# Two attention stages regrouped on TensorE: long blocks of one stationary shape in the first, row tiles in the second

## The edit

In attention A the order of blocks on TensorE is new. Scores of a quad, wide and late, stand in one block, weighing in one block (quad 0 still has a transposing block inside it), and full width work (projections, transposes) is put together between them. The late scores of quad 0 join those of its pairs in the same banks, with one exp. The late scores of quad 3 and the ends are one block too. The sums of squared keys use all 128 rows with a weight of 0.5. The spins around the pairs are gone, and queries of quads 2 and 3 are projected earlier; the raw copy is now that of quad 3. One of the copies of transposed queries moves from ScalarE to VectorE, that of the transposed ends from VectorE to ScalarE; the last transposed heads go to two banks, and the two engines that copy them no longer wait for one another. In stage B each row tile has its own statistics, power on GpSimd, normalization, transpose, key and query projection. In the last experts stage the shared expert's square and down projection come one place earlier.

```diff
 JOBS = [("pair", 0), ("pair", 1), ("late", 0), ("even", 1), ("odd", 1), ("late", 1), ("even", 2), ("odd", 2), ("late", 2),
-        ("even", 3), ("odd", 3), ("ends", 0), ("late", 3)]
-JOB_SIMS = [1, 2, 3, 4, 4, 5, 6, 6, 7, 8, 8, 9, 10]
+        ("even", 3), ("odd", 3), ("late", 3), ("ends", 0)]
+JOB_SIMS = [1, 2, 2, 3, 3, 4, 5, 5, 6, 7, 7, 8, 8]
 RING = 4
-LONG_FIRST = (1, 0)
-
-
-
-SPINS_START, SPINS_ROWS, SPINS_COPY, SPINS_PAIR, SPINS_X, SPINS_HOP, SPINS_NORM, SPINS_EXP = 17, 1, 0, 2, 3, 3, 3, 5
-SPINS_LATE, SPINS_MEANS, SPINS_GATES, SPINS_DOWN = 14, 4, 3, 4
+LAST_ORDER = (1, 0)
+
+
+
+SPINS_START, SPINS_ROWS, SPINS_COPY, SPINS_PAIR, SPINS_X, SPINS_HOP, SPINS_NORM = 17, 1, 0, 2, 3, 3, 3
+SPINS_LATE, SPINS_TILE, SPINS_SIM, SPINS_MEANS, SPINS_GATES, SPINS_DOWN = 14, 2, 5, 4, 3, 4
...
-        ksq = sb("ksq", [DH, BLOCKS * P])
+        ksq = sb("ksq", [P, BLOCKS * P])
...
-        ones = sb("ones", [P, P])
+        halves_of = sb("halves_of", [P, P])
...
+        b_rows = [ring[0][:, 0:P], two[:, 0, 0:P]]
+        b_queries = [tr[:, 0:P], ring[0][:, 0:P]]
+        b_keys = [ring[1][:, 0:P], two[:, 1, 0:P]]
         b_sims = [ring[3][:, 0:P], yb[:, 0:SEQ]]
-        b_queries = [tr[:, 0:P], ring[0][:, 0:P]]
         y_banks = [(ring[0][:, 0:P], ring[3][:, 0:P])] + [(tr[:, 0:P], yb[:, 0:P])] * 3
         up_banks = [two[:, 0], two[:, 1], ring[2], ring[3], two[:, 0], two[:, 1]]
         row_banks = [ring[0], ring[3]]
         pair_banks, pairT_banks = [ring[1][:, 0:SEQ], ring[2][:, 0:SEQ]], [ring[3], tr]
-        q_banks = [None, two[:, 1], yb, yb]
+        heads_banks, last_heads = [yb, tr], [(tr, 0), (yb, 0)]
+        q_banks = [None, two[:, 1], yb, two[:, 0]]
...
-            for j in range(3):
-                mask(j)
+            mask(0)
             query_norms(2)
+            mask(1)
+            mask(2)
+            query_norms(3)
             pool.wait_ge(s_ld_wq[2], 16)
             pool.dma_start(half[:], half_in).then_inc(s_ld_half, 16)
-            mask(3)
-            mask(4)
-            query_norms(3)
-            mask(5)
-            for j in range(6, len(JOBS)):
+            for j in range(3, len(JOBS)):
...
-            norm_rstd(2)
+            pool.wait_ge(s_b_ve0, 1)
+            nc.gpsimd.tensor_tensor(rstd[:, 0:1], ve[:, 0:1], neghalf[:, 0:1], ALU.pow).then_inc(s_b_rstd0, 1)
+            pool.wait_ge(s_ve, 2)
+            nc.gpsimd.tensor_tensor(rstd[:, 1:2], ve[:, 1:2], neghalf[:, 0:1], ALU.pow).then_inc(s_rstd, 1)
             norm_rstd(3)
-            last_experts(LONG_FIRST)
+            last_experts(LAST_ORDER)
...
+            def query_taken(g):
+                dve.wait_ge(s_qT_psum, g)
+                nc.vector.tensor_copy(qT[:, 2 * g:2 * g + 2], tr.rearrange("p (j q) -> p j q", j=2)).then_inc(s_qT, 1)
+
             def raw_taken():
-                dve.wait_ge(s_q_psum, 2)
-                nc.vector.tensor_copy(q_raw[:], q_banks[2]).then_inc(s_q_raw, 1)
+                dve.wait_ge(s_q_psum, 3)
+                nc.vector.tensor_copy(q_raw[:], q_banks[3]).then_inc(s_q_raw, 1)
...
             query_squares(2)
+            query_taken(1)
             raw_taken()
-            heads_normed(0)
             queries_scaled(2)
             query_sums(3)
             query_squares(3)
             queries_scaled(3)
+            heads_normed(0)
             heads_normed(1)
             heads_take(0)
             dve.wait_ge(s_ld_late, 16)
             ts(ebias_half[:].rearrange("p t e -> p (t e)"), lt("ebias"), 0.5, None, ALU.add).then_inc(s_ebias, 1)
             heads_normed(2)
             heads_take(1)
+            heads_take(2)
             ends_normed()
-            heads_take(2)
-            ends_take()
             heads_normed(3)
             heads_take(3)
...
             dve.wait_ge(s_y_psum[0], 2)
             nc.vector.bn_stats(stats[:, 0, :], y_banks[1][0]).then_inc(s_bn, 1)
+            dve.wait_ge(s_bn, 2 * TILES + 1)
+            nc.vector.bn_aggr(mv[:, 0, :], stats[:, 0, :]).then_inc(s_b_mv, 1)
+            dve.wait_ge(s_b_mv, 1)
+            ts(ve[:, 0:1], mv[:, 0, 1:2], LN_EPS, None, ALU.add).then_inc(s_b_ve0, 1)
             dve.wait_ge(s_y_psum[1], 2)
-            dve.wait_ge(s_x[1], 2)
             nc.vector.bn_stats(stats[:, 1, :], y_banks[1][1]).then_inc(s_bn, 1)
-            norm_moments(2)
-            norm_centre(2)
-            norm_apply(2)
+            dve.wait_ge(s_bn, 2 * TILES + 2)
+            nc.vector.bn_aggr(mv[:, 1, :], stats[:, 1, :]).then_inc(s_mv, 1)
+            dve.wait_ge(s_mv, 3)
+            ts(ve[:, 1:2], mv[:, 1, 1:2], LN_EPS, None, ALU.add).then_inc(s_ve, 1)
+
+            def b_normed(t):
+                dve.wait_ge(s_b_rstd0, 1) if t == 0 else dve.wait_ge(s_rstd, 2)
+                dve.wait_ge(s_x[t], 2)
+                ts(normed[:, t], x[:, t], mv[:, t, 0:1], rstd[:, t:t + 1], ALU.subtract, ALU.mult).then_inc(s_normed[t], 1)
+
+            def b_key(t):
+                dve.wait_ge(s_b_k_psum, t + 1)
+                ts(kTb[:, t * P:(t + 1) * P], b_keys[t], hd("bk"), -CAUSAL_SCALE, ALU.add, ALU.mult).then_inc(s_b_kT, 1)
+
+            b_normed(0)
+            b_normed(1)
             dve.wait_ge(s_b_tT_psum, 2)
-            nc.vector.tensor_copy(tT[:, P:], ring[3][:, 0:P]).then_inc(s_b_tT_dve, 1)
-            dve.wait_ge(s_b_k_psum, 1)
-
-            ts(kTb[:], ring[1][:, 0:SEQ], hd("bk"), -CAUSAL_SCALE, ALU.add, ALU.mult).then_inc(s_b_kT, 1)
-            for i, t in enumerate(LONG_FIRST):
+            nc.vector.tensor_copy(tT[:, P:], b_rows[1]).then_inc(s_b_tT_dve, 1)
+            b_key(0)
+            b_key(1)
+            for i, t in enumerate(LAST_ORDER):
...
-                src = score_banks[(JOB_SIMS[j] - 1) % 2]
                 act.wait_ge(s_sim, JOB_SIMS[j])
                 if kind == "pair":
-                    activate(p0[:, g], src[:, :, 0:MAIN], ACT.Exp, bias=shift[:], scale=krn[:, 0:1]).then_inc(s_exp, 1)
+                    activate(p0[:, g], score_banks[g][:, :, 0:MAIN], ACT.Exp, bias=shift[:], scale=krn[:, 0:1]).then_inc(s_exp, 1)
+                elif kind == "late" and g == 0:
+                    activate(p1[:, 0:2].rearrange("p c s q -> p (c s) q"), banks[:, 0:4, SEQ:SEQ + P], ACT.Exp, bias=shift[:],
+                             scale=krn[:, 1:2]).then_inc(s_exp, 1)
...
+            query_square(2)
             exps(0)
             exps(1)
-            query_square(2)
             exps(2)
-            query_taken(1)
             query_square(3)
             exps(3)
             exps(4)
+            exps(5)
             query_taken(2)
-            exps(5)
-            exps(6)
-            exps(7)
+            for j in range(6, 9):
+                exps(j)
             query_taken(3)
-            for j in range(8, len(JOBS)):
+            for j in range(9, len(JOBS)):
                 exps(j)
 
-            act.wait_ge(s_oT_psum, QUADS)
-            act.wait_ge(s_oT, QUADS)
-            nc.scalar.copy(oT[:, PAIRS - 1, 0:MAIN], tr[:, MAIN:2 * MAIN]).then_inc(s_oT_act, 1)
+            act.wait_ge(s_oT_ends_psum, 1)
+            for s in range(2):
+                own = slice(s * DH, (s + 1) * DH)
+                got = ring[2][0:DH, s * PAIRS * ENDS:(s + 1) * PAIRS * ENDS].rearrange("p (c q) -> p c q", q=ENDS)
+                last = nc.scalar.copy(oT[own, :, MAIN:], got)
+            last.then_inc(s_oT_ends, 1)
+            act.wait_ge(s_oT_psum, QUADS + 1)
+            nc.scalar.copy(oT[:, PAIRS - 1, 0:MAIN], yb[:, 0:MAIN]).then_inc(s_oT_act, 1)
...
-            take_second(1)
-            act.wait_ge(s_bn, 2 * TILES + 1)
-            nc.scalar.copy(x[:, 0], y_banks[1][0]).then_inc(s_x[0], 1)
+            for t in range(TILES):
+                act.wait_ge(s_y_psum[t], 2)
+                act.wait_ge(s_bn, 2 * TILES + t + 1)
+                nc.scalar.copy(x[:, t], y_banks[1][t]).then_inc(s_x[t], 1)
+
+            def b_query(t):
+                act.wait_ge(s_b_q_psum, t + 1)
+                activate(qTb[:, t * P:(t + 1) * P], b_queries[t], ACT.Identity, bias=hd("bq")).then_inc(s_b_qT, 1)
+
             act.wait_ge(s_b_tT_psum, 1)
-            nc.scalar.copy(tT[:, 0:P], yb[:, 0:P]).then_inc(s_b_tT_act, 1)
-            for i, t in enumerate(LONG_FIRST):
-                act.wait_ge(s_b_q_psum, i + 1)
-                activate(qTb[:, t * P:(t + 1) * P], b_queries[t], ACT.Identity, bias=hd("bq")).then_inc(s_b_qT, 1)
-            for i, t in enumerate(LONG_FIRST):
+            nc.scalar.copy(tT[:, 0:P], b_rows[0]).then_inc(s_b_tT_act, 1)
+            b_query(0)
+            b_query(1)
+            for i, t in enumerate(LAST_ORDER):
...
                 act.wait_ge(s_l_up_shared, 1)
                 activate(sr4[:], ring[1][:, 0:SEQ + P], ACT.Relu).then_inc(s_l_relu_shared, 1)
+                act.wait_ge(s_l_relu_shared, 1)
+                activate(sq4[:], sr4[:], ACT.Square).then_inc(s_l_sq_shared, 1)
                 act.wait_ge(s_l_up, 5)
                 activate(hl[:, 4], up_banks[4][:], ACT.Relu).then_inc(s_l_relu, 1)
```

(154 more changed lines are left out.)

27 lines of the change are left out of this document (12 added, 15 removed).

## The program it belongs to

```python
def attn_a(x):                      # 16 heads of 64, one K and V for all heads
    k, v = split(x @ Wkv)           # two learned null keys and values are put ahead
    q = heads(layer_norm(x, gamma) @ Wq)
    q, k = l2norm(q) * q_scale, l2norm(k) * k_scale
    sim = einsum('bhid,bjd->bhij', q, k) * 8.0
    sim = where(causal_mask (the first 64 rows see the first 64 columns freely), -max, sim)
    out = einsum('bhij,bjd->bhid', softmax(sim), v)
    return out @ Wout
def attn_b(x):                      # one head of 128
    Q, K, V = x @ Wq.T + bq, x @ Wk.T + bk, x @ Wv.T + bv
    return softmax(where(causal, Q @ K.T / sqrt(128), -inf)) @ V
def ffn(x):                         # 8 experts, top 2, hidden 176, squared relu, and a shared expert
    ...
x = x + attn_a(ln(x)); x = x + ffn(ln(x)); x = x + attn_b(ln(x)); x = x + ffn(ln(x))
```

## Where the time went without the edit

| | |
|---|---|
| time, median of 3 (lowest to highest) | 70.48 us (70.32 to 70.64) |
| profiled execution: its time, and its span on the slowest core | 70.59 us, 68.9 us |
| spans of the 8 cores | 67.9 to 68.9 us |
| PE busy | 62.0 us, 90% |
| DVE / ACT / POOL busy | 56% / 47% / 38% |
| share of the chain that ended last: PE / DVE / POOL / DMA / ACT | 73 / 6 / 5 / 5 / 4% |
| PE busy from 14 to 18, 18 to 22, 22 to 26, 26 to 30 and 30 to 34 us | 4.00, 3.51, 3.83, 4.00, 4.00 us of 4 each |
| PE busy from 48 to 52 us (stage B) | 3.08 us of 4 |
| granted TensorE clock | 1.00 in all of these stretches |

### One profiled run, no edit

The page is one execution under the profiler, slowest core; times in us unless marked ns, Lnnn a source line. Parts: engine busy times, 40 slices in busy tenths (PEclk is TensorE's granted clock), DMA queues, the critical chain, the costliest instruction groups (busy, mean ns, idle before and its releaser), DMA issues.

```text
span 68.9 us, 1685 instructions; the slowest of 8 cores (67.9 to 68.9 us)
## 1 busy us (share of the span) xinstructions
PE 62.0 (90%) x636; PEld 48.7 (71%) x636; DVE 38.4 (56%) x140; ACT 32.7 (47%) x72; POOL 26.1 (38%) x59
## 2 busy tenths in 40 slices
PE   3985999999997989999999989999958999999950
PEld 2743769568776968988799767689926877777830
DVE  0057656248085129065462886998653529799820
ACT  2602464478239294970002324485212445699720
POOL 5604097945937965439400087100030001460000
PEclk9999999999999999999999999999999999999999
DMA  0641798000005994011011111000000000000002
GB/s 0 149 120 37 170 278 336 22 0 10 0 0 66 166 190 87 10 29 37 11 28 22 26 29 37 20 10 0 0 0 0 0 0 0 0 10 0 0 0 76
DMA packets 3944, 3.40 MB, mean 49 GB/s; under 512 B 2272, under 2 KB 3424, under 8 KB 3936
## 3 DMA queue, kind: packets, MB, share of 16 engines
q1 hardware_dynamic: 3504, 2.37, 12.5%
q0 software_dynamic: 144, 0.85, 7.3%
q10 hardware_dynamic: 288, 0.07, 0.4%
HBM read 3.62 MB, written 0.13 MB: 54 GB/s over the span
## 4 chain that ended last, share of the span: by engine, by line
PE 73%; DVE 6%; POOL 5%; DMA 5%; ACT 4%; issue 2%; DVEq 0%; POOLq 0%
PE banks L915 60%; DMA x_sb<-in_x 5%; PE banks L1078 3%; PE banks L1211 3%; POOL rn L320 2%; ACT p L792 2%; PE banks L986 2%; POOL rstd L312 1%; POOL rstd L308 1%; DVE qn L500 1%; PE banks L1346 1%; PE banks L1117 1%; PE banks L974 1%; PE banks L1310 1%; PE banks L1272 1%
## 5 line engine op out<-in xcount | busy, mean ns | idle before, releaser
L915 PE MATMUL banks<-idle 128*128 128x256 bf16 x65 | 11.0, 311 | 1.1 <-DVE idle L431 1.1
L308 POOL TENSOR_TENSOR rstd<-ve,neghalf 128x2 f32<-128x2 f32 x3 | 2.1, 699 | 20.1 <-DVE ve L416 20.1
L915 PEld LDWEIGHTS banks<-idle 128*128 128x128 bf16 x65 | 7.2, 114 | 2.5 <-DVE idle L431 1.1
L915 PE MATMUL banks<-qT,kT 64*128 64x254 f32 (+3 forms) x76 | 7.6, 325 | 0.0
L915 PE MATMUL banks<-vals,p 128*64 128x65 f32 x192 | 7.2, 226 | 0.3 <-POOL p L337 0.3
L915 PEld LDWEIGHTS banks<-vals,p 128*64 128x64 f32 x192 | 6.3, 137 | 1.5 <-issue 1.3
L915 PEld LDWEIGHTS banks<-qT,kT 64*128 64x128 f32 (+1 forms) x76 | 5.6, 181 | 1.5 <-issue 1.0
L337 POOL TENSOR_SCALAR_AFFINE_SELECT p<-p 128x128 f32<-128x128 f32 (+1 forms) x16 | 4.3, 293 | 4.3 <-ACT p L792 3.0
L792 ACT ACTIVATE p<-banks,shift,krn 128x508 f32<-128x508 f32 x6 | 4.3, 772 | 3.3 <-PE banks L915 3.3
L320 POOL TENSOR_TENSOR rn<-ss,neghalf 128x8 f32<-128x8 f32 x3 | 4.9, 1647 | 0.1
L915 PE MATMUL banks<-wq,xgT 128*128 128x256 f32 (+1 forms) x20 | 4.7, 357 | 0.0
(11 more groups left out here) (202 smaller groups left out, 131.1 us busy)
## 6 DMA issues: line engine op xcount, KB each, us to landing
half<-in_half POOLq DMA_DIRECT2D x1, 832.0 KB, 8.5
wout<-in_wout SPq DMA_DIRECT2D x1, 512.0 KB, 6.4
late<-in_late SPq DMA_DIRECT2D x1, 396.0 KB, 7.0
wdn<-half SPq DMA_DIRECT2D x24, 16.0 KB, 1.8
wq<-in_wq SPq DMA_DIRECT2D x2, 128.0 KB, 3.8
wq<-in_wq SPq DMA_DIRECT2D x1, 256.0 KB, 4.5
x_sb<-in_x SPq DMA_DIRECT2D x1, 128.0 KB, 3.3
kvw<-in_kvw SPq DMA_DIRECT2D x1, 128.0 KB, 4.1
```

What stands on the lines that cost most here:

```text
L308: nc.gpsimd.tensor_tensor(rstd[:], ve[:], neghalf[:, 0:TILES], ALU.pow).then_inc(s_rstd, 1)
L915: return nc.tensor.matmul(out_, lhsT, rhs, start=start, stop=stop, skip_group_check=True)
```

## Expected

TensorE was taken to bound the kernel from 14 to 34 us. Gains of 1.0 + 0.5 + 0.1 + 0.3 = 1.9 us, less 0.3 us of returning waits, took 70.48 to 68.9 us, between 67.9 and 70.2.

## Measured

The edit saved 4.0% of the run time.

| | before | after |
|---|---|---|
| time, median (lowest to highest) | 70.48 us (70.32 to 70.64) | 67.50 us (67.37 to 67.89) |
| ratio to the runs of before beside it, 95% interval | | 0.9595 (0.9569 to 0.9621) |
| median span of the 8 cores | 68.10 us | 65.45 us |
| PE busy | 62.0 us, 90% | 60.8 us, 92% |

The kernel is 4.05% faster, about 2.9 us.

What follows compares the result with a forecast made beforehand.

Steps and rivals of the forecast that it cites:

- the changes of shape: Attention A on TensorE: 9 to 11 fewer switches of stationary shape at 0.10 us each, about 1.0 us gained.
- the old waits: Attention A, transposes of queries: waits should mostly go, as next quad's scores and weighing cover norms and masks; 0.5 us gained.
- the spins: Attention A: the two spins go, but where they stood was a wait that real work now fills; 0.1 us gained.
- stage B: First statistics to first scores, 4.24 us before: tile 0 runs ahead, narrower key projections and copies help; 0.3 us gained.
- The 0.3 us that would come back: Allowance against the gains: some of the saved time returns as waits on exps, masks or banks, 0.3 us.
- The strongest way to the other side: Long blocks feed ScalarE and GpSimd in bursts; TensorE waits 0.4 to 0.6 us per quad; 71.0 us; slower had chance 0.08.
- the prediction's doubt: Stage B: GpSimd's two powers of up to 0.73 us, one after the other, give most of the lead back for tile 1.

## Review

### Why the prediction was wrong

**What set the outcome.** The new order of TensorE in attention A: fewer changes of the stationary shape, and the waits it lets go. Of the 3.15 us that the trace shows, attention A has 2.38, stage B 0.67 and the last experts 0.10 us. In attention A, the changes of stationary shape fell from 30 to 19 by the timelines; the instructions are the same but for two spins. The price of one change was measured by 12 small matmuls of the full shape put either inside blocks of scores and weighing or beside blocks of their own shape: with the same instructions and 24 changes more, the stretch from the first scores to the gate sums went from 25.57 to 28.66 us, 0.129 us for each change. 11 of them are 1.42 us, the largest single part. The Trainium skill, "TensorEngine Tiling (Array Packing)", under "Tiling Modes", says that changing the tiling mode, not just the tile, drains TensorE; the trace agrees, since each such change cost time and, at the four changes inside the first quad's scores, the weight loads waited 0.33 us for nothing that another engine did.

**The step that failed: the sizes in the sum.** The mechanism was right, but every gain was taken too small: the changes of shape at 1.0 us for 1.42, the old waits at 0.5 for 0.86, the spins at 0.1 for 0.22, stage B at 0.3 for 0.67, and the last experts at nothing for 0.10 us. The largest misses are the price of a change of shape, stage B and the waits.

**Changes of shape: 0.10 us each was taken, 0.129 us came.** The prediction took 0.10 us from two blocks of weighing, 32 instructions in 1.14 us and 16 in 0.62 us, and 9 to 11 changes, together 1.0 us. The count was right at its upper end. The block of 32 was a poor choice: it stands ahead of a projection and took 0.06 us more to the next start than the same 32 instructions later in attention A, 1.08 us. With that block and the one of 16 behind it, 0.61 us, the same sum gives 0.14 us. Scores that take turns with projections cost more still: 16 score and 4 projection instructions took 3.16 us in turns, and after the change 1.50 us for the scores in one block and 0.48 + 0.53 us for the projections. Cost of this step: 0.4 us.

**Waits that go: 0.5 us was taken, 0.86 us went.** By the starts of blocks on one core, the waits at the transposes of quads 2 and 3 and at the weighing of quad 1 cost 0.26 + 0.24 + 0.36 us. The wait of 0.20 us in the profile before stands for 0.26 us by the starts, and the wait at the weighing was not in the prediction's reading.

**Spins: 0.1 us was taken, 0.22 us came.** The two spins held TensorE from 11.93 to 12.15 us, and the projections that stand there now had to be done in any case, so all 0.22 us were gained.

**The 0.3 us that would come back: 0.27 us came, by luck.** In the changed kernel the second quad's scores wait 0.11 us for an exp, and the weighing ahead of the third quad's scores takes 1.24 us in place of 1.08. No row stood behind the 0.3 us, and the waits that could have come are larger. With two projections of the kernel before moved ahead of the first scores, and nothing else, it became 0.8 us slower: the late scores waited 0.53 us for an exp and the projection of quad 3 0.80 us for a copy out of its bank. With only GpSimd's masks and norms put back in their old order, the changed kernel took 68.92 us in place of 67.50: TensorE waited 0.84 and 0.59 us for scaled queries. The strongest way to the other side, 0.4 to 0.6 us of waits per quad, is what a part of this change gives, not the whole.

**Attention A added up.** 1.42 + 0.86 + 0.22 - 0.27 = 2.23 us of the 2.38 us. The other 0.15 us may lie in the four changes between the first quad's scores and projections: the run with the two projections moved gives them 0.78 us, where four times 0.129 is 0.52 us.

**Stage B: 0.3 us was taken, 0.67 us came.** The prediction counted the stage from the statistics of tile 1, 4.24 us to the scores; from the first statistics it was 4.72 us, and after the change 4.05 us. It held that two powers on GpSimd one after the other give most of the lead back for tile 1. They took 0.57 and 0.56 us against 0.73 us for one of both tiles, and the first began 0.87 us behind the start of the spins instead of 1.37 us, as its statistics no longer wait for a copy. Tile 1 was normalized 2.43 us behind that start, against 2.60: so far the prediction's doubt was right, 0.17 us. The mis-sized term lies behind it. From there to the scores it took 1.71 us instead of 2.21, because tile 0 is transposed, copied and projected while tile 1 is still on its way, and tile 1's projections are half as wide. With stage B alone put back the stretch is 4.81 us again, for 4.14 us, and the kernel took 67.97 us.

**The bounds.** 1.0 + 0.5 + 0.1 + 0.3 - 0.3 = 1.6 us were forecast, about 2.9 us measured. All four gains were taken too small and the one loss about as it came, so the errors have one sign, and a range that reached only 1 us below the forecast missed. On three of the eight cores 0.26 to 0.55 us was lost besides in the last weighing block of the changed kernel, from a cause that stays open; no term of the sum stood for it.

### What to carry to other kernels

Where TensorE is busy throughout, count the changes of stationary shape (rows x columns of the tile) in its program, price them by one block whole against the same block cut, and join blocks. Then walk the other engines through the new order: exps, norms, masks and bank copies must still be ready, and what is not must be moved in the same change, or the joined block only turns the time saved into waiting. For "waits that may come back", look for a row that names the wait before a size is given to it.

### What the runs showed of the hardware

- A change of the stationary shape between 64x128 or 128x64 and 128x128 cost 0.129 us on average over 24 changes (25.57 to 28.66 us, on all eight cores within 0.03 us): about 0.15 us at scores and 0.12 us at weighing. Four changes between scores and projections of 256 moving columns cost 0.78 us together. A direct change between 64x128 and 128x64 was not measured alone.
- Such a loss is in no idle time of the PE rows: the rows of scores before and after it overlap. The starts of the next blocks show it. The weight loads show it in part: they idle 0.33 us at some changes, 0.17 us or not at all at others.
- A float32 matmul instruction of the full shape with only 4 moving columns took 0.11 us, one of weighing, with 65 columns and half the stationary columns, about 0.03 us in its block (48 in 1.55 us). Small full matmuls are not free fillers.
